# Expert layers of a six-phase transformer kernel: score products and maximum products issued slot by slot, one head of each, from opposite row halves of TensorE

**Profiler page.** One profiled execution on the slowest core, in us unless ns is written; L12 is line 12 of the kernel. 1 busy time (PEld: TensorE's weight loads), 2 busy tenths in 40 slices (PEclk: granted clock), 3 DMA queues, 4 the chain that ended last, 5 costly groups with the idle time before them and its releaser, 6 DMA issues.

```text
span 1739.5 us, 29682 instructions
## 1 busy us (share of the span) xinstructions
PE 1233.4 (71%) x10496; PEld 812.9 (47%) x10496; DVE 983.3 (57%) x3088; ACT 774.6 (45%) x1753; POOL 683.8 (39%) x662
## 2 busy tenths in 40 slices
PE   3688888888534678887888545755477977878853
PEld 2466666666411235445555443433133645555543
DVE  6434444444736666777773337882666677776331
ACT  0344444343111556666666321322255666666632
POOL 3323332234532224544444546762212455444452
PEclk9999998899755878889998877886587999899867
DMA  7000000000012223433422220002222343332233
GB/s 224 0 2 1 1 1 1 2 1 1 1 63 78 81 66 123 131 113 107 131 74 76 82 73 1 0 0 70 77 75 72 123 125 120 116 121 72 75 96 103
DMA packets 116331, 116.61 MB, mean 67 GB/s; under 512 B 9288, under 2 KB 100040, under 8 KB 116040
## 3 DMA queue, kind: packets, MB, share of 16 engines
q1 hardware_dynamic: 105184, 77.99, 14.5%
q0 software_dynamic: 11008, 36.81, 6.4%
HBM read 73.01 MB, written 42.15 MB: 66 GB/s over the span
## 4 chain that ended last, share of the span: by engine, by line
PE 41%; DVE 18%; issue 15%; ACT 10%; POOL 9%; DMA 4%; SPq 2%; POOLq 0%; ACTq 0%; DVEq 0%
DVE NM L1936 6%; PE bank L1383 5%; PE bank L1346 4%; PE bank L1412 4%; PE bank L1157 3%; PE bank L1360 3%; PE bank L1399 3%; ACT HB L998 2%; PE bank L1214 2%; POOL rs L680 2%; POOL scr_x L771 1%; PE bank L1274 1%; PE bank L1421 1%; PE bank L1185 1%; DMA XD<-scr_x 1%
## 5 line engine op out<-in xcount | busy, mean ns | idle before, releaser
L1936 DVE TENSOR_REDUCE NM<-bank 128x2 f32<-128x512 f32 x512 | 345.9, 686 | 249.9 <-PE bank L1412 246.9
L1022 ACT ACTIVATE PBS<-bank 128x512 f32<-128x512 f32 x512 | 287.4, 599 | 292.0 <-PE bank L1399 291.8
L680 POOL TENSOR_TENSOR rs<-ve,half 128x4 f32<-128x4 f32 x88 | 90.2, 1025 | 512.6 <-DVE ve L1844 334.8
L1412 PE MATMUL bank<-KS,QS 48*128 48x256 bf16 x1024 | 117.5, 314 | 130.7 <-DVE NM L1936 103.8
L1383 PE MATMUL bank<-PBS,V 128*32 128x256 f32 x2048 | 160.0, 437 | 2.4 <-ACT PBS L1022 2.4
L1399 PE MATMUL bank<-QS,KS 50*128 50x256 bf16 x1024 | 110.1, 297 | 58.5 <-ACT PBS L1022 27.8
L1412 PEld LDWEIGHTS bank<-KS,QS 48*128 48x128 bf16 x1024 | 43.5, 102 | 183.1 <-DVE NM L1936 151.0
L895 ACT ACTIVATE DB<-bank 128x512 f32<-128x512 f32 x64 | 38.2, 597 | 154.9 <-PE bank L1171 151.2
L771 POOL DMA_INDIRECT scr_x<-XS,POS x64 | 63.6, 994 | 103.2 <-DVE POS L1903 84.2
L1399 PEld LDWEIGHTS bank<-QS,KS 50*128 50x128 bf16 x1024 | 30.4, 96 | 151.8 <-issue 91.9
L1346 PE MATMUL bank<-XT,W 128*128 128x128 f32 x512 | 78.2, 300 | 25.9 <-ACT HB L998 25.6
(11 more groups left out here) (302 smaller groups left out, 2813.6 us busy)
## 6 DMA issues: line engine op xcount, KB each, us to landing
QS<-scr_q SPq DMA_DIRECT2D x64, 192.0 KB
KS<-scr_k SPq DMA_DIRECT2D x64, 192.0 KB
XD<-scr_x SPq DMA_DIRECT2D x16, 448.0 KB, 4.0
scr_q<-PQ SPq DMA_DIRECT2D x32, 192.0 KB, 2.2
scr_k<-PQ SPq DMA_DIRECT2D x32, 192.0 KB, 2.2
scr_q<-PQ SPq DMA_DIRECT2D x32, 128.0 KB, 2.1
scr_k<-PQ SPq DMA_DIRECT2D x32, 128.0 KB, 2.1
scr_y<-YB SPq DMA_DIRECT2D x16, 256.0 KB, 2.3
```

The source lines that it names most:

```text
L680: pool.tensor_tensor(rs_[:, :], ve_[:, :], half[:, 0:ve_.shape[1]], ALU.pow).then_inc(rstd_sem, 1)
L1022: act.activation(PB[i % PB_SLOTS][:, :, :], bank[1 + i % 2][:, :].rearrange("p (k t) -> p k t", k=2), ACT.Exp).then_inc(A.e, 1)
L1412: last = pe.matmul(bank[3 + a][:, u * T:(u + 1) * T], QS[par][r, b, g + u, qt * P:(qt + 1) * P], KS[par][r, b, g + u, :], start=True, stop ...
L1936: dve.tensor_reduce(NM[:, 2 * b + qt, h:h + 3:2], bank[3 + i % 2][:, :].rearrange("p (u t) -> p u t", u=2), AX_X, ALU.max, negate=True).th ...
```

**Timings so far.**

| | us |
|---|---|
| median of 3 runs | 1742.03 |
| the profiled execution | 1741.31 |
| its span from first to last instruction | 1739.5 |
| the two expert stretches with slots, about | 521.9 to 957 and 1215 to 1647 |
| PE / DVE / ACT / GpSimd busy, of the span | 1233.4 / 983.3 / 774.6 / 683.8 |

**Task.**

```python
scores = jnp.einsum('bqhd,bkhd->bhqk', q, k) * scale
probs = jax.nn.softmax(scores, axis=-1)
attn = jnp.einsum('bhqk,bkhd->bqhd', probs, v).reshape(B, T, D_MODEL)
attn = attn @ Wo + bo
x = _layer_norm(src + attn, ln1_g, ln1_b)
expert_idx = jnp.remainder(jnp.floor(keys).astype(jnp.int32), N_EXPERTS)
for e in range(N_EXPERTS):
    h = jax.nn.relu(x @ W1[e] + b1[e])
    y = h @ W2[e] + b2[e]
    ff_out = ff_out + jnp.where((expert_idx == e)[..., None], y, 0.0)
```

**Change tried.**

`scores` is now called in every slot instead of every second. One call issues two score products of one head (row half `s % 2`, bank `1 + s % 2`) and two maximum products of the opposite row half (bank `3 + s % 2`), in turn: score, maximum, score, maximum. The wait at its head is one slot looser than before for the first slot of a pair (it asks for exponentials and reductions up to slot `i-2`). For the second slot it is the count that the whole pair waited for before. Both waits now stand ahead of all four products. The increments are 1 per slot instead of 2 per pair. DVE reads the same banks in the same order; only which heads the bank holds, and so the column of `NM`, is swapped.

```diff
                     if att:
-                        if later(q):
-                            pe.wait_ge(A.e, q)
+                        if later(q - 1):
+                            pe.wait_ge(A.e, q - 1)
                         if s == 0:
                             pe.wait_ge((A.ml0, A.ml1)[b], c * 32)
                             pe.wait_ge(A.vcopied, c)
-                        for kt in range(2):
-                            for a in range(2):
-                                r = slice(64 * a, 64 * a + KROWS)
-                                last = pe.matmul(bank[1 + a][:, kt * T:(kt + 1) * T],
...
-                        last.then_inc(A.s, 2)
                     if mx:
...
-                        if later(c * 32 + i):
-                            pe.wait_ge(A.red, c * 32 + i)
+                        if later(c * 32 + (i - 1)):
+                            pe.wait_ge(A.red, c * 32 + (i - 1))
...
+                    for k in range(2):
+                        if att:
+                            r = slice(64 * (s % 2), 64 * (s % 2) + KROWS)
+                            last_s = pe.matmul(bank[1 + s % 2][:, k * T:(k + 1) * T],
+                                               KS[1 - par][r, b, s // 2, k * P:(k + 1) * P],
+                                               QS[1 - par][r, b, s // 2, :], start=True, stop=True)
+                        if mx:
+                            qt, g, a = s // 8, s % 8 // 2 * 2, 1 - s % 2
+                            r = slice(64 * a, 64 * a + SLOTS * D1)
+                            last_m = pe.matmul(bank[3 + s % 2][:, k * T:(k + 1) * T],
+                                               QS[par][r, b, g + k, qt * P:(qt + 1) * P],
+                                               KS[par][r, b, g + k, :], start=True, stop=True)
+                    if att:
+                        last_s.then_inc(A.s, 1)
+                    if mx:
+                        last_m.then_inc(A.mx, 1)
...
-                        if i % 2 == 0:
-                            scores(c, par, i, mx, att)
+                        scores(c, par, i, mx, att)
...
-                            qt, a, g = s // 8, s % 2, s % 8 // 2 * 2
+                            qt, a, g = s // 8, 1 - s % 2, s % 8 // 2 * 2
```

More of the change, by code:

```diff
@@ L1395, in scores @@
                             pe.wait_ge(A.vcopied, c)
-                        for kt in range(2):
-                            for a in range(2):
-                                r = slice(64 * a, 64 * a + KROWS)
-                                last = pe.matmul(bank[1 + a][:, kt * T:(kt + 1) * T],
-                                                 KS[1 - par][r, b, s // 2, kt * P:(kt + 1) * P],
-                                                 QS[1 - par][r, b, s // 2, :], start=True, stop=True)
@@ L1402, in scores @@
-                        last.then_inc(A.s, 2)
                     if mx:
-                        qt, g = s // 8, s % 8 // 2 * 2
-                        if later(c * 32 + i):
-                            pe.wait_ge(A.red, c * 32 + i)
+                        if later(c * 32 + (i - 1)):
+                            pe.wait_ge(A.red, c * 32 + (i - 1))
                         if s == 0:
                             pe.wait_ge((A.qkl0, A.qkl1)[b], c * 64 + 64)
[L1409 to L1414, removed]
@@ L1415, in scores @@
-                        last.then_inc(A.mx, 2)
+                    for k in range(2):
[10 more added lines that the diff above has]
+                                               KS[par][r, b, g + k, :], start=True, stop=True)
```

**Outcome.** Faster: a run takes 0.83% less time than it did.

The changed kernel takes 1730.83 us in the median of 20 runs, the kernel before 1746.07 on the same chips: a ratio of 0.9917, 95% interval 0.9899 to 0.9936, or 14.5 us less. Single executions of one kernel lie up to 16 us apart (23 us in a later set of the kernel before), and the profiled execution of before from which the prediction was worked out (1741.31) was one of its shorter ones. So the medians say how much was won, and the traces only where.

What follows compares the result with a forecast made beforehand. Light steps were taken as bound by an SP and DMA tail, heavy ones by PE-DVE waits. Per layer 1.8 + 4.35 - 1.0 = 5.15 us, 10.3 for two, off 1741.31, plus 0.7: 1731.5 us; range 1714 to 1743, forecast's own 1722 to 1737.

Steps and rivals of the forecast that it cites:

- Light steps: Steps 0 to 2: only time up to the first scratch write shrinks, 0.6 us each, 1.8 us a layer.
- The tail of 19 to 20 us: End of steps 0 to 2: SP and DMA scratch writes and reads, without slots, claimed to stay 19 to 20 us.
- Heavy steps: Steps 3 to 7: reductions start earlier at the join and slots 24 to 29, 0.87 us each, 4.35 a layer.
- the second wait: PE meets 2 waits per slot instead of per pair: 0.05 us wake-up each, hidden behind products under way.
- Step 8: Two products of one group share a row half: +0.11 us for about 9 of 16 pairs, +1.0 us a layer.
- DVE's idle time: Sign in the changed profile: DVE's idle time before reductions falls by over 80 us, far more than the kernel's time.
- Rival (a): Heavy steps: DVE and ACT stay ahead, PE stops less and keeps full clock, about 1711 us; chance 0.12.
- Rival (b): Heavy steps: GpSimd's queue or ACT's ReLU absorbs the gain, only light steps win, about 1740 us; chance 0.16.
- Rival (c): Steps with both product kinds: score products tied to reductions delay exponentials, then queries and keys, 1753 us; chance 0.12.
- Rival (d): Pairs of slots: score and maximum products do not overlap, +0.44 us a pair, +53 us, 1785 us; chance 0.05.

Runs made afterwards that it cites:

- pair_waits: Changed kernel with the lead of one slot taken out and the interleaving kept: 1748.73 us, ratio to before 1.0014.
- apart: Changed kernel with both score products ahead of the reduction wait and maximum products behind it, not interleaved, lead kept: 1727.02 us, ratio to before 0.9895.
- same_half: Changed kernel with score and maximum products of a slot in the same row half: 1759.75 us, ratio to before 1.0079.
- light_only: Kernel before with the change made only in steps -1 to 2 of each layer: 1744.07 us, ratio to before 1.0000.
- swap_waits: Changed kernel with the two waits of a slot swapped, reduction first and exponential second: 1728.76 us, ratio to before 0.9901.
- heavy_only: Kernel before with the change made only in steps 3 and on of each layer: 1737.27 us, ratio to before 0.9950.
- The last two experiments: apart with every fourth slot's weighted sums ahead of the reduction wait: between score products and wait, 1708.65 us; ahead of the score products too, 1700.26 us.

**Why the prediction was right, and where it was off.**

- **The time and the mechanism.** 1730.8 us against 1731.5, 14.5 us won against 10.3, inside the forecast's own range. That the gain comes from the lead of a slot is shown by *pair_waits* and *apart*, that it needs opposite halves by *same_half*. The nearness of the two times is luck: the start of the sum was 4 us too low and the gain 4 us too small, and within steps 3 to 7 the gain lies in other steps than the sum was read from.
- **Light steps, 0.6 us each.** The tail of 19 to 20 us is there, and what shrank lies ahead of it, as said. The traces show some 1 us a step, most of it in step 0; *light_only* times it at nothing, with room for a gain or a loss of 4 us for six steps. My 3.6 fits both, and neither run confirms it.
- **Heavy steps, 0.87 us each.** This is the term that was worst placed. I read it from steps 5 and 6, and steps 4 to 6 gave nothing on average in the traces (+1.2 us for the six of an execution, where my sum had -5.2). A step of the shorter kind takes 52.6 or 52.7 us against 53.0, so 0.3 to 0.4 us, and more steps are of the longer kind. A cost was missing too: I set the second wait at 0.05 us and called it hidden. It stands where PE stops, and there the wake-up takes 0.15 us instead of 0.06, 7 times a step or 0.6 us of waiting; taking it away gave 0.2 us of step length in *swap_waits*. The gain came from step 3, 1.8 us a layer instead of 0.87, in *heavy_only* as in the changed kernel; its cause was not found. By time, steps 3 to 8 gave 9 us, against 8.7 less 2.0 in my sum.
- **Step 8, +1.0 us.** +0.1 to +1.4 a layer, of the right sign and size but within what two traces tell.
- **DVE's idle time, "by far more than the kernel's time".** This step failed: 16 us. I had reasoned that reductions would follow each other while the step stayed the same; but PE kept stopping (at slots 3 and 5 and at 16 or 17 in each of steps 4 to 6, as said), and DVE's idle time is the other side of those stops. It can fall only as the step does.
- **Rival (a), 1711.** It didn't come about, for the reason that I gave: the other work stood behind unchanged waits. The last two experiments move one piece of it ahead of the wait and land at 1709 and 1700, below the lower end of my range.
- **Rival (b)** would have left all heavy steps out; *heavy_only* excludes that. For steps 4 to 6 it is near to what the traces show, with PE's stops for the ReLU at 7.0 us before and 7.4 after in steps 3 to 6. **Rival (c)** names a cost that is small if it is there: the medians of *apart* and of the changed kernel differ by 4 us, within their intervals. **Rival (d)**: products of opposite halves do overlap; *same_half* is what it looks like when they don't, at 29 us and not 53.

**What to carry to other kernels.**

Where an engine stops for another, first ask what stands behind the wait in its queue, and move ahead of it a piece whose result nobody awaits soon: here that took another 1.0% and 1.4% off *apart*, while moving all the other work of odd slots in the changed kernel added 12% through a third engine's queue. Two waits on one instruction aren't alike: here the one named last was woken 0.09 us later, so name first the one that is usually satisfied last, and read the time from its release to the start. And a gain of 0.8% needs medians on both sides, since single executions here (1722 to 1738 us against 1737 to 1752) would have told anything from a loss of 1 us to a gain of 30.

**What the runs showed of the hardware.**

**TensorE started products out of the order of the program when they lay in different row halves.** In *apart* the two score products of a slot stand ahead of its two maximum products, yet:

```profile
735.65 0.28 PE L1398 MATMUL bank<-QS,KS 50*128 50x256 bf16 x1
...
735.66 0.28 PE L1410 MATMUL bank<-KS,QS 48*128 48x256 bf16 x1
...
735.77 0.27 PE L1398 MATMUL bank<-QS,KS 50*128 50x256 bf16 x1
735.77 0.38 PE L1410 MATMUL bank<-KS,QS 48*128 48x256 bf16 x2
```

The first maximum product (735.66) starts 0.11 us before the second score product (735.77). So it is in 347 of the 448 slots that have both kinds. That the program has them in the order of the code shows where PE stops for the reduction between them; both score products have started by then:

```profile
751.17 0.39 PE L1398 MATMUL bank<-QS,KS 50*128 50x256 bf16 x2
752.28 0.39 PE L1410 MATMUL bank<-KS,QS 48*128 48x256 bf16 x2 [0.73 <-DVE NM L1933]
```

Between a maximum product and the score product of the next slot, which lies in the same half, the order of the starts was kept every time. The Trainium skill, "TensorE: Matmul & The Clock Gate", Part 3, has products start and end strictly in the order of the program, and takes from it that one increment on the last product suffices; in this trace the order of the starts holds within a row half alone; of the ends it says nothing, since the profile models them. The likely reason why interleaving in the code brought nothing is that the engine does it itself.

**A second semaphore at one product lengthens the wake-up from the one that is named last.** With the reduction last, in the changed kernel, it takes 147 ns from the reduction and 55 ns from the exponential; with the exponential last, in *swap_waits*, 58 ns from the reduction and 145 ns from the exponential. The last wait stands in an instruction of its own of 51 ns ahead of the weight load (L1398 and L1397 above), which fits the difference of 89 ns in part; what makes up the rest is not shown.
